# Layer norms' reciprocal square roots in an adaLN block (SSM and top-1 MoE): from ScalarE and VectorE to a power on GpSimd

## The chip, the cores and the metric

The kernel runs on one core of a Trainium2 chip. The metric is the device time in microseconds of one execution. Three executions of the kernel before took 237.08, 233.77 and 234.5 us; the median is 234.5.

## The reference

Four sequences of 1024 tokens with 128 channels pass through one block. Cut to what matters:

```python
mod = (silu(c) @ wmod).reshape(4, 6, 1, 128)       # sa, ca, ga, sb, cb, gb; ga, gb kept away from 0
h = layernorm(x) * (1 + ca) + sa                   # first layer norm, eps = 1e-5
# state space layer: Bu = h @ b_bar; h_t = h_{t-1} * a_bar + Bu_t; y = Re(hs @ C) + D*h
r = h + y
x = x + ga * (layernorm(r) * gamma + beta)         # second layer norm
h = layernorm(x) * (1 + cb) + sb                   # third layer norm
# top-1 mixture of 8 experts 128 -> 512 -> 128 with softmax weight
gate = softmax(h @ Wg + bg); e = argmax(gate)
x = x + gb * gate[e] * (silu(h @ W1[e] + b1[e]) @ W2[e] + b2[e])
```

All three layer norms divide by sqrt(var + 1e-5) over the 128 channels.

## The kernel before

One program for each engine is written by hand, and each engine runs its instructions in the order written; semaphores are the only thing between engines. A **group** is one sequence: 8 tiles of 128 tokens, so that a statistic of a group is a tile of 128x8. Groups go through a pipeline of rounds -1 to 5. In round r group r is in the scan and the second norm, group r-1 in the third norm and the gate, group r-2 in the choice of experts and the ranks, and group r+1 or r+2 in the first norm. After that, 39 expert tiles gather their rows, compute and scatter them; they need the rows that SP writes to DRAM from pay (last one behind weight(3)) and the tables of indices.

The norms before. First and third: VectorE takes `bn_stats` (L951) and five small instructions (L955 to L961) that give 4 times the variance in sm[4] or sm3[4]; the semaphore is stats1 or stats3. ScalarE takes the square root with scale 0.25 and bias eps (std_1 L526, gate3 L577). VectorE takes the reciprocal (ln1_end L971, ln3_end L1134), and for the first norm also the shift -mean/std (L973). ScalarE applies it: norm1 (L534), scale3 (L595, result hg). Second: ScalarE sums squares of the output of TensorE (spread2, L553), takes the root (L557), VectorE the reciprocal (L1116), and then gated (L1122), the normed and gated output.

Names on GpSimd, in the order of one round: readout (L420, two halves: state times table, which TensorE's mix reads), shift(r-2) (L459, two halves), residual(r+1) (L401), join(r) (L408, two halves: gated plus x, gives x2), and in round 1 split_b2 (L449, L452, three casts and two subtractions). On VectorE in one round: scan_part (L1104, scan L1109) first half, choose(r-2) (L1142 to L1163), scan_part second half, ln3(r-1), ranks(r-2) (L1178 to L1186 and eight one-hot compares L1190), ln3_end, ln2(r), ln1_end(r+2), weight(r-3). In round 4 choose(2) and ln3(3) come before ranks(2). join(r) waits for gated; ln3(r) waits for join(r). ScalarE's exponentials (L582) are each followed by a one-element square root (L584, and L619 once), which brings the table of the square root back ahead of its use.

Of the kernel before, what the change touches and what calls it, by code (L numbers as in the profile page):

```python
# [77 lines left out]
def adaln_block(nc, u, lnr, imag, B_mat, C_mat, D, gamma, beta, Wg, bg, W1, b1, W2, b2, c, wmod, out):  # L78
# [18 lines left out]
    with ctx:  # L97
        def sb(name, shape, dt=F32):
            return ctx.enter_context(nc.sbuf_tensor(name, shape, dt))

        def sem(name):
            return ctx.enter_context(nc.semaphore(name))
# [20 lines left out]
        iota_r = sb("iota_r", [P, NE])  # L123
        eps = sb("eps", [P, 1])
        quarter = sb("quarter", [P, 1])
        sign = sb("sign", [P, 1])
# [129 lines left out]

        stats1, std1, rstd1 = sem("stats1"), sem("std1"), sem("rstd1")
        xn_ready, xnT_ready, hT_ready = sem("xn_ready"), sem("xnT_ready"), sem("hT_ready")
        bh_ready, drive_ready, z_ready = sem("bh_ready"), sem("drive_ready"), sem("z_ready")
        xc_ready, std2, gated_ready = sem("xc_ready"), sem("std2"), sem("gated_ready")  # L260
        x2_ready, stats3, std3, rstd3 = sem("x2_ready"), sem("stats3"), sem("std3"), sem("rstd3")
        x2T_ps, x2T_ready = sem("x2T_ps"), sem("x2T_ready")
# [45 lines left out]
        def col(i):  # L308
            return cols[:, i:i + 1]
# [45 lines left out]
        def _(pool):  # L355
# [23 lines left out]
            s = step(nc.gpsimd.tensor_scalar(cent[:, :], ident[:, :], -1.0 / DM, None, ALU.add))  # L379
            pool.wait_ge(pool_step, s)  # L380
            nc.gpsimd.memset(ones_b[:, :], 1.0).then_inc(consts, 1)


# [7 lines left out]
            then(nc.gpsimd.tensor_scalar(b, a, ROUND, -ROUND, ALU.add, ALU.add))  # L391
            then(nc.gpsimd.tensor_tensor(a, a, b, ALU.subtract))
            then(nc.gpsimd.tensor_scalar(b, t, col(F2), None, ALU.mult))
            then(nc.gpsimd.tensor_tensor(a, a, b, ALU.add))
# [60 lines left out]
            def shift(g):  # L455
                for h in range(2):
# [4 lines left out]
                                            ALU.add).then_inc(h2_ready, 1)  # L461

            for r in ROUNDS[1:-1]:
                if there(r):
                    readout(r)
                if r == 0:
                    pool.wait_ge(modb_copied, 2)
                    residual(0)
                    pool.wait_ge(pool_step, later_constants())
                    join(0)  # L470
                if there(r - 2):
                    shift(r - 2)
                if there(r + 1):
                    s = residual(r + 1)
                    pool.wait_ge(pool_step, s)
                if there(r) and r > 0:
                    join(r)
                if r == 1:
                    split_b2()
                if r == NG:  # L480
                    shift(r - 1)
# [28 lines left out]
        def _(act):  # L510
# [12 lines left out]

            def std_1(g):
                act.wait_ge(stats1, g + 1)
                nc.scalar.activation(sm[:, g % 2, 5, :], sm[:, g % 2, 4, :], ACT.Sqrt, bias=eps[:, :],  # L526
                                     scale=0.25).then_inc(std1, 1)

            def norm1(g):
# [18 lines left out]
            def spread2(g):  # L548
                for h in range(2):
                    act.wait_ge(xc_ready, 2 * g + h + 1)  # L550
                    for t in range(TPH):
                        q = h * TPH + t
                        i = nc.scalar.activation(sq[:, q, :], xc_bank[h][:, t * P:(t + 1) * P], ACT.Square,  # L553
                                                 accum_out=sm2[:, g % 2, 0, q:q + 1])
                        step(i)
                act.wait_ge(act_step, act_n[0])
                nc.scalar.activation(sm2[:, g % 2, 1, :], sm2[:, g % 2, 0, :],  # L557
                                     ACT.Sqrt, bias=eps[:, :], scale=1.0 / DM).then_inc(std2, 1)

# [14 lines left out]

            def gate3(g):
                act.wait_ge(stats3, g + 1)
                nc.scalar.activation(sm3[:, g % 2, 5, :], sm3[:, g % 2, 4, :], ACT.Sqrt, bias=eps[:, :],  # L577
                                     scale=0.25).then_inc(std3, 1)

            def exponentials(g):  # L580
                act.wait_ge(lsh_ready, g + 1)
                nc.scalar.activation(lex[:, g % 2, :, :], lex[:, g % 2, :, :], ACT.Exp).then_inc(lex_ready, 1)  # L582
                if g + 1 < NG:
                    step(nc.scalar.activation(warm[:, g:g + 1], eps[:, :], ACT.Sqrt))  # L584

            def scale3(g):
                act.wait_ge(rstd3, g + 1)
                if g >= 2:
# [8 lines left out]

            std_1(0)
            norm1(0)
# [16 lines left out]
            for h in range(2):  # L616
                nc.scalar.activation(tab2[:, h * HALF:(h + 1) * HALF], banks[3 + h][:, :],
                                     ACT.Copy).then_inc(tab2_ready, 1)
            step(nc.scalar.activation(warm[:, NG:NG + 1], eps[:, :], ACT.Sqrt))  # L619

# [3 lines left out]

            std_1(1)
            act.wait_ge(modb_ps, 1)
# [6 lines left out]
            for r in ROUNDS[1:]:  # L633
# [6 lines left out]
                if r == 0:  # L640
                    modulate1(1)
                    for g in range(1, NG):
                        act.wait_ge(modb_ps, 2 + g)
                        copy_rows(g)
                if there(r - 1):
                    gate3(r - 1)
                if there(r + 2):
                    std_1(r + 2)
                if there(r - 1):
# [274 lines left out]
        def _(dve):  # L924
# [23 lines left out]
            def stats(g, s_in, six, small, what):  # L948
# [7 lines left out]
                step(V.tensor_tensor(m(1), q(1), q(4), ALU.subtract))  # L956
                step(V.tensor_tensor(m(2), q(2), q(5), ALU.add))
                after(n[0] - 1)
                step(V.tensor_tensor(m(3), m(1), m(1), ALU.mult))
                after()  # L960
                V.scalar_tensor_tensor(m(4), m(2), 4.0 / DM, m(3), ALU.mult, ALU.add).then_inc(what, 1)  # L961

# [6 lines left out]
            def ln1_end(g):  # L969
                dve.wait_ge(std1, g + 1)  # L970
                step(V.reciprocal(sm[:, g % 2, 6, :], sm[:, g % 2, 5, :]))  # L971
                after()
                V.scalar_tensor_tensor(sm[:, g % 2, 7, :], sm[:, g % 2, 0, :], -0.5, sm[:, g % 2, 6, :],  # L973
                                       ALU.mult, ALU.mult).then_inc(rstd1, 1)
# [138 lines left out]
            def ln2(g):  # L1113
                dve.wait_ge(std2, g + 1)
                dve.wait_ge(modb_copied, 1 if g == 0 else NG + 1)
                step(V.reciprocal(sm2[:, g % 2, 2, :], sm2[:, g % 2, 1, :]))  # L1116
                after()
                for t in range(TPG):
# [7 lines left out]
            def ln3(g):  # L1126
# [3 lines left out]
                stats(g, lambda t: pay[:, g * TPG + t, DM:2 * DM], st3, sm3, stats3)  # L1130

            def ln3_end(g):
                dve.wait_ge(std3, g + 1)
                V.reciprocal(sm3[:, g % 2, 6, :], sm3[:, g % 2, 5, :]).then_inc(rstd3, 1)  # L1134

# [69 lines left out]
            for r in ROUNDS[1:]:  # L1205
# [13 lines left out]
                if there(r - 2) and r < NG:  # L1219
                    ranks(r - 2)  # L1220
                if there(r - 1):
                    ln3_end(r - 1)
                if there(r):
# [140 lines left out]
```

## Time and profile before

| | us |
|---|---|
| median of three executions | 234.5 |
| lowest, highest | 233.77, 237.08 |
| span of the profiled execution | 237.1 |
| its own time | 237.08, the highest of the three |
| VectorE busy, GpSimd busy | 147.0, 138.8 |
| ScalarE busy | 126.0 |
| TensorE matmul busy | 166.8 |
| first gather of an expert tile | 124.3 |

The profile is of one execution. Busy time is a sum over all stages; the part up to 117 us holds the norms, the scan and the choice of experts, and the part behind 124 us the expert tiles. A busy time of one instruction includes what it stood still once it had begun, for instance for a port of the memory; an idle time ahead of an instruction is put down to whoever released it.

### The profile page before, as it was taken

Reading aid. Unit: us, or ns where it says so; the run is one execution under the profiler, and the core shown is the slowest. Engines: PE = TensorE matmul, PEld = TensorE weight load, DVE = VectorE, ACT = ScalarE, POOL = GpSimd, SP = SyncE. Lnnn points to the kernel's source line nnn. Section 1 sums busy time; section 2 is a strip of 40 time slices with the busy share of each in tenths; the row PEclk is TensorE's granted clock in tenths of the full one; section 3 lists DMA queues with packets and bytes.
Section 4 is the critical chain, followed back from the end, with each engine's and each line's share of the span. In section 5 each row is a group of like instructions: output and inputs, shape, how many; then the busy total and the mean of one; then the engine's idle time right before and its main releaser. Section 6 shows DMA issues by size and latency. Waiting matters only on the chain.

```text
span 237.1 us, 4194 instructions
## 1 busy us (share of the span) xinstructions
PE 166.8 (70%) x1059; PEld 137.1 (58%) x1060; DVE 147.0 (62%) x462; ACT 126.0 (53%) x392; POOL 138.8 (59%) x140
## 2 busy tenths in 40 slices
PE   0918499768566675660123999999999999989910
PEld 0505187257255454550122999998998888878810
DVE  3698992895999999789950244454544454444310
ACT  3494467863962554759500656566565555545500
POOL 6980264854757425714007577777777777777730
PEclk9999958797999689777555799999999999999975
DMA  4699700000039700321974523324333333334100
GB/s 124 158 313 336 226 0 1 0 3 0 1 90 164 105 0 1 110 69 66 297 173 115 151 76 112 96 84 107 102 98 89 91 110 96 89 104 108 33 4 0
DMA packets 23095, 23.13 MB, mean 98 GB/s; under 512 B 2960, under 2 KB 19526, under 8 KB 23080
## 3 DMA queue, kind: packets, MB, share of 16 engines
q1 hardware_dynamic: 19104, 12.77, 21.6%
q0 software_dynamic: 3744, 9.79, 14.8%
q10 hardware_dynamic: 232, 0.40, 0.6%
q8 instruction: 6, 0.10, 0.2%
q14 instruction: 9, 0.07, 0.1%
HBM read 14.54 MB, written 8.86 MB: 99 GB/s over the span
## 4 chain that ended last, share of the span: by engine, by line
DVE 26%; PE 25%; POOL 15%; issue 13%; DMA 7%; ACT 3%; POOLq 0%; DVEq 0%; SPq 0%; ACTq 0%
PE bank L892 7%; PE bank L876 7%; DVE state L1109 4%; POOL out_x L491 4%; POOL hg L486 4%; POOL hT L486 4%; DMA rows<-pay 3%; DVE st L951 3%; DVE OB L1190 3%; PE bank L755 2%; PE bank L757 2%; DVE drive L1104 2%; DMA hT<-rows,gidx_i 2%; DMA hg<-rows,gidx_i 1%; DVE gated L1122 1%
## 5 line engine op out<-in xcount | busy, mean ns | idle before, releaser
L673 ACT ACTIVATE xn<-bank,gated 128x128 f32<-128x128 f32 x156 | 44.6, 368 | 28.4 <-PE bank L876 28.4
L491 POOL DMA_INDIRECT out_x<-gated,sidx_i x39 | 40.1, 1027 | 14.4 <-issue 11.9
L892 PE MATMUL bank<-W2s,xn 128*128 x312 | 45.2, 288 | 0.0
L876 PE MATMUL bank<-gated 128*128 128x128 f32 x312 | 44.2, 287 | 0.0
L1299 DVE COPY gated<-W1s 128x516 f32 x39 | 19.3, 494 | 34.0 <-PE bank L876 20.5
L876 PEld LDWEIGHTS bank<-gated 128*128 128x128 f32 x312 | 39.5, 199 | 0.9 <-issue 0.4
L892 PEld LDWEIGHTS bank<-W2s,xn 128*128 128x128 f32 x312 | 37.7, 191 | 2.6
L486 POOL DMA_INDIRECT hg<-rows,gidx_i x20 | 19.9, 994 | 20.7 <-DMA rows<-pay 14.9
L420 POOL TENSOR_TENSOR tabs<-state,tabs 128x512 f32<-128x512 f32 x8 | 10.4, 1300 | 24.0 <-DVE state L1109 14.1
L666 ACT COPY gated<-bank 128x128 f32<-128x128 f32 x39 | 10.4, 267 | 23.9 <-PE bank L868 23.1
L486 POOL DMA_INDIRECT hT<-rows,gidx_i x19 | 18.8, 987 | 5.8 <-issue 5.2
L408 POOL TENSOR_TENSOR pay<-gated,x 128x512 f32<-128x512 f32 x8 | 10.0, 1266 | 16.6 <-DVE gated L1122 16.6
L755 PE MATMUL bank<-Dc,hT 128*128 128x128 f32 x64 | 15.1, 324 | 4.9 <-POOL tabs L420 4.9
L785 PE MATMUL bank<-rmat,x2T 128*128 128x136 f32 x64 | 12.2, 353 | 8.4 <-ACT hg L595 8.4
L785 PEld LDWEIGHTS bank<-rmat,x2T 128*128 128x128 f32 x64 | 11.2, 253 | 10.2 <-issue 10.2
L553 ACT ACTIVATE sq<-bank 128x128 bf16<-128x128 f32 x32 | 8.4, 278 | 15.3 <-PE bank L757 15.3
L755 PEld LDWEIGHTS bank<-Dc,hT 128*128 128x128 f32 x64 | 11.8, 230 | 5.7 <-POOL tabs L420 5.5
L1306 DVE SCALAR_TENSOR_TENSOR xn<-bank,hg 128x128 f32<-128x128 f32 x20 | 7.0, 350 | 12.8 <-PE bank L892 12.8
L757 PE MATMUL bank<-Cc,tabs 128*128 128x128 f32 x64 | 14.6, 316 | 0.0
L745 PE MATMUL bank<-hT,BT 128*128 128x512 f32 x16 | 11.8, 828 | 3.3 <-DVE drive L1104 3.1
L534 ACT ACTIVATE xn<-x,sm 128x128 f32<-128x128 f32 x32 | 12.7, 480 | 1.6 <-DVE sm L973 1.6
L459 POOL TENSOR_TENSOR pay<-hg,modb 128x512 f32<-128x512 f32 x8 | 10.0, 1274 | 5.5 <-ACT hg L595 5.5
(227 smaller groups left out, 316.1 us busy)
## 6 DMA issues: line engine op xcount, KB each, us to landing
rows<-pay SPq DMA_DIRECT2D x4, 1028.0 KB, 6.4
x<-in_L_attn_u SPq DMA_DIRECT2D x4, 512.0 KB, 5.4
W1s<-in_L_ffn_W SPq DMA_DIRECT2D x8, 256.0 KB, 6.2
W2s<-in_L_ffn_W SPq DMA_DIRECT2D x8, 256.0 KB, 6.0
rows<-modb SPq DMA_DIRECT2D x4, 512.0 KB, 9.9
out_x<-gated,sidx_i POOLq DMA_INDIRECT x39, 2.3
wm<-in_L_wmod ACTq DMA_DIRECT2D x1, 384.0 KB, 3.9
hg<-rows,gidx_i POOLq DMA_INDIRECT x20, 3.1
```

Source lines behind the costliest of these rows:

```text
L420: nc.gpsimd.tensor_tensor(z[:, g % 2, s], state[:, s], tab2[:, s], ALU.mult).then_inc(z_ready, 1)
L486: nc.gpsimd.indirect_dma_start(grow[j % GROW], None, rows, bass.IndirectOffsetOnAxis(ap=gidx_i[:, j:j + 1], axis=0)).then_inc(row_in[j % G ...
L491: nc.gpsimd.indirect_dma_start(out_rows, bass.IndirectOffsetOnAxis(ap=sidx_i[:, j:j + 1], axis=0), outb[j % 4], None, bounds_check=NTOK - ...
L534: i = nc.scalar.activation(xn[:, g % 2, t, :], x[:, g * TPG + t, :], ACT.Identity, bias=sm[:, g % 2, 7, t:t + 1], scale=sm[:, g % 2, 6, t: ...
L673: i = nc.scalar.activation(hid[j.mod2][:, k, :], banks[2 + j.mod2][:, k * P:(k + 1) * P], ACT.Silu, bias=w1t[j.mod2][:, DH + k:DH + k + 1])
L745: nc.tensor.matmul(bh_bank[:, :], BT[:, :], hT[:, g % 2, h * HALF:(h + 1) * HALF], start=True, stop=True).then_inc(bh_ready, 1)
L755: nc.tensor.matmul(xc_bank[h][:, t * P:(t + 1) * P], hT[:, g % 2, s:s + P], Dc[:, :], start=True, stop=False)
L757: i = nc.tensor.matmul(xc_bank[h][:, t * P:(t + 1) * P], z[:, g % 2, s:s + P], Cc[:, :], start=False, stop=True)
L785: i = nc.tensor.matmul(hg_bank(g, t // 2)[:, o:o + GW], x2T[:, g % 2, t * P:(t + 1) * P], rmat[:, g, :], start=True, stop=True)
L876: i = nc.tensor.matmul(banks[2 + j.mod2][:, k * P:(k + 1) * P], w1t[j.mod2][:, k * P:(k + 1) * P], hTt[j.mod2][:, :], start=True, stop=True)
L892: i = nc.tensor.matmul(banks[6 + j.mod2][:, 0:DM], hid[j.mod2][:, k, :], W2s[:, bass.ds(e, 1), k, :].rearrange("p o d -> p (o d)"), start= ...
L1299: V.tensor_copy(w1t[j.mod2][:, :], W1s[:, bass.ds(e, 1), :].rearrange("p o w -> p (o w)")).then_inc(w1t_ready, 1)
```

## The change

The reciprocal square root becomes one GpSimd instruction: `tensor_tensor` with the operation pow, of the variance (128x8) and a tile nhalf of -0.5. The first and third norms' statistics on VectorE now give the variance with eps in it: eps times 128 is added in the third small instruction, and the factors 4 and 1 become 1 and 0.25, in the same number of instructions. For the second norm ScalarE writes sum/128 + eps with Identity (semaphore var2). Roots, reciprocals and the four instructions that brought the table of the square root back are gone. scale3 waits for pow3 on GpSimd, ln1_end for pow1, ln2 for pow2.

```diff
+            s = step(nc.gpsimd.memset(nhalf[:, :], -0.5))
+            pool.wait_ge(pool_step, s)
             nc.gpsimd.memset(ones_b[:, :], 1.0).then_inc(consts, 1)
+            def rstd_1(g):
+                pool.wait_ge(stats1, g + 1)
+                nc.gpsimd.tensor_tensor(sm[:, g % 2, 6, :], sm[:, g % 2, 4, :], nhalf[:, :], ALU.pow).then_inc(pow1, 1)
+            def rstd_2(g):
+                pool.wait_ge(var2, g + 1)
+                nc.gpsimd.tensor_tensor(sm2[:, g % 2, 2, :], sm2[:, g % 2, 1, :], nhalf[:, :], ALU.pow).then_inc(pow2, 1)
+            def rstd_3(g):
+                pool.wait_ge(stats3, g + 1)
+                nc.gpsimd.tensor_tensor(sm3[:, g % 2, 6, :], sm3[:, g % 2, 4, :], nhalf[:, :], ALU.pow).then_inc(pow3, 1)
...
             then(nc.gpsimd.tensor_tensor(a, a, b, ALU.subtract))
+            rstd_1(0)
             then(nc.gpsimd.tensor_scalar(b, t, col(F2), None, ALU.mult))
...
+            rstd_1(1)
             for r in ROUNDS[1:-1]:
                 if there(r):
                     readout(r)
...
+                    rstd_1(2)
+                    rstd_2(0)
                     join(0)
+                if there(r - 1):
+                    rstd_3(r - 1)
                 if there(r - 2):
                     shift(r - 2)
+                if r == 1:
+                    rstd_1(3)
+                if there(r) and r > 0:
+                    rstd_2(r)
                 if there(r + 1):
                     s = residual(r + 1)
...
-            def std_1(g):
-                act.wait_ge(stats1, g + 1)
-                nc.scalar.activation(sm[:, g % 2, 5, :], sm[:, g % 2, 4, :], ACT.Sqrt, bias=eps[:, :],
-                                     scale=0.25).then_inc(std1, 1)
...
                 nc.scalar.activation(sm2[:, g % 2, 1, :], sm2[:, g % 2, 0, :],
-                                     ACT.Sqrt, bias=eps[:, :], scale=1.0 / DM).then_inc(std2, 1)
+                                     ACT.Identity, bias=eps[:, :], scale=1.0 / DM).then_inc(var2, 1)
...
-            def gate3(g):
-                act.wait_ge(stats3, g + 1)
-                nc.scalar.activation(sm3[:, g % 2, 5, :], sm3[:, g % 2, 4, :], ACT.Sqrt, bias=eps[:, :],
-                                     scale=0.25).then_inc(std3, 1)
...
-                if g + 1 < NG:
-                    step(nc.scalar.activation(warm[:, g:g + 1], eps[:, :], ACT.Sqrt))
...
-                act.wait_ge(rstd3, g + 1)
+                act.wait_ge(pow3, g + 1)
...
-                step(V.tensor_tensor(m(2), q(2), q(5), ALU.add))
+                step(V.scalar_tensor_tensor(m(2), q(2), DM * EPS, q(5), ALU.add, ALU.add))
...
-                dve.wait_ge(std1, g + 1)
-                step(V.reciprocal(sm[:, g % 2, 6, :], sm[:, g % 2, 5, :]))
-                after()
+                dve.wait_ge(pow1, g + 1)
...
-                dve.wait_ge(std2, g + 1)
+                dve.wait_ge(pow2, g + 1)
                 dve.wait_ge(modb_copied, 1 if g == 0 else NG + 1)
-                step(V.reciprocal(sm2[:, g % 2, 2, :], sm2[:, g % 2, 1, :]))
-                after()
...
-            def ln3_end(g):
-                dve.wait_ge(std3, g + 1)
-                V.reciprocal(sm3[:, g % 2, 6, :], sm3[:, g % 2, 5, :]).then_inc(rstd3, 1)
```

GpSimd, the rest of round 1 and the beginning of round 2, before. tabs is readout's output z, x residual's, pay join's or shift's.

```order
L420 TENSOR_TENSOR tabs<-state,tabs 128x512 [waits state_ready]
L401 TENSOR_TENSOR x<-x,gbeta 128x1024 [waits xn_ready]
L408 TENSOR_TENSOR pay<-gated,x 128x4x128 [waits gated_ready,pool_step]
L408 TENSOR_TENSOR pay<-gated,x 128x4x128 [waits gated_ready]
L449 CAST b2h<-b2w 8x128 [waits b2_in]
```

The same place in the change; its readout is L436, residual L417, join L424, the powers L388 (first norm), L392 (second), L396 (third).

```order
L436 TENSOR_TENSOR tabs<-state,tabs 128x512 [waits state_ready]
L396 TENSOR_TENSOR sm<-sm,nhalf 128x8 [waits stats3]
L388 TENSOR_TENSOR sm<-sm,nhalf 128x8 [waits stats1]
L392 TENSOR_TENSOR sm<-sm,nhalf 128x8 [waits var2]
L417 TENSOR_TENSOR x<-x,gbeta 128x1024 [waits xn_ready]
L424 TENSOR_TENSOR pay<-gated,x 128x4x128 [waits gated_ready,pool_step]
L424 TENSOR_TENSOR pay<-gated,x 128x4x128 [waits gated_ready]
L465 CAST b2h<-b2w 8x128 [waits b2_in]
```

Three powers, with waits for VectorE's statistics and ScalarE's var2, have come between readout and residual.

GpSimd in round 2, before:

```order
L420 TENSOR_TENSOR tabs<-state,tabs 128x512 [waits state_ready]
L459 TENSOR_TENSOR pay<-hg,modb 128x4x128 [waits hg_ready] x2
L401 TENSOR_TENSOR x<-x,gbeta 128x1024 [waits xn_ready]
L408 TENSOR_TENSOR pay<-gated,x 128x4x128 [waits gated_ready,pool_step]
L408 TENSOR_TENSOR pay<-gated,x 128x4x128 [waits gated_ready]
```

and in the change, where shift is L475:

```order
L436 TENSOR_TENSOR tabs<-state,tabs 128x512 [waits state_ready]
L396 TENSOR_TENSOR sm<-sm,nhalf 128x8 [waits stats3]
L475 TENSOR_TENSOR pay<-hg,modb 128x4x128 [waits hg_ready] x2
L392 TENSOR_TENSOR sm<-sm,nhalf 128x8 [waits var2]
L417 TENSOR_TENSOR x<-x,gbeta 128x1024 [waits xn_ready]
L424 TENSOR_TENSOR pay<-gated,x 128x4x128 [waits gated_ready,pool_step]
L424 TENSOR_TENSOR pay<-gated,x 128x4x128 [waits gated_ready]
```

Shift now stands behind a wait for the third norm's statistics of group 1, and residual behind one for the second norm's sum of squares of group 2.

ScalarE in rounds 3 and 4, before (hg is scale3, lex the exponentials, x2T the transposed copy):

```order
L595 ACTIVATE hg<-bank,sm 128x136 x8
L582 ACT_TABLE_LOAD
L582 ACTIVATE lex<-lex 128x64
L584 ACT_TABLE_LOAD
L584 ACTIVATE warm<-eps 128x1
L572 ACTIVATE x2T<-bank 128x512 x2
```

and in the change:

```order
L608 ACTIVATE hg<-bank,sm 128x136 x8
L597 ACTIVATE lex<-lex 128x64
L592 ACTIVATE x2T<-bank 128x512 x2
L608 ACTIVATE hg<-bank,sm 128x136 x8
L597 ACTIVATE lex<-lex 128x64 x2
```

Both loads and the one-element root are gone from between the exponentials and the next copy.

## Rows read from the trace of the kernel before

**Rows 1.** The page, busy time of each engine, share of the span, instructions

```profile
PE 166.8 (70%) x1059; PEld 137.1 (58%) x1060; DVE 147.0 (62%) x462; ACT 126.0 (53%) x392; POOL 138.8 (59%) x140
```

**Rows 2.** The page, chain that ended last, by engine

```profile
DVE 26%; PE 25%; POOL 15%; issue 13%; DMA 7%; ACT 3%; POOLq 0%; DVEq 0%; SPq 0%; ACTq 0%
```

**Rows 3.** Chain in time, 60 to 96 us: start us, length us, what

```profile
68.27 1.29 DVE state L1109
...
72.17 1.23 DVE sm L956
73.40 2.30 DVE sm L957
...
77.22 1.22 DVE OB L1190 x7
...
78.65 0.05 DVE gated L1122
...
88.47 1.66 DVE st L951 x8
...
93.93 1.22 DVE OB L1190 x7
```

**Rows 4.** Groups by line, ScalarE: busy us, mean ns, idle before

```profile
L582 ACT ACT_TABLE_LOAD x4 | 5.1, 1283 | 0.1
L584 ACT ACT_TABLE_LOAD x3 | 3.8, 1283 | 0.1
L577 ACT ACTIVATE sm<-sm,eps 128x8 f32<-128x8 f32 x4 | 1.2, 292 | 3.7 <-DVE sm L961 3.7
```

**Rows 5.** Waits: us in total, times, longest

```profile
DVE sm L1116 <- ACT sm L557: 4.1, 1, 4.1
DVE sm L1134 <- ACT sm L577: 2.7, 2, 2.3
```

**Rows 6.** Timeline, GpSimd: start us, us, instruction, idle before

```profile
53.95 2.34 POOL L401 TENSOR_TENSOR x<-x,gbeta 128x1024 f32<-128x1024 f32 x1
60.72 2.49 POOL L408 TENSOR_TENSOR pay<-gated,x 128x512 f32<-128x512 f32 x2 [4.43 <-DVE gated L1122]
63.16 1.21 POOL L449 CAST b2h<-b2w 8x128 bf16<-8x128 f32 x1
...
66.14 1.34 POOL L420 TENSOR_TENSOR tabs<-state,tabs 128x512 f32<-128x512 f32 x1
...
70.87 2.50 POOL L459 TENSOR_TENSOR pay<-hg,modb 128x512 f32<-128x512 f32 x2
73.32 2.35 POOL L401 TENSOR_TENSOR x<-x,gbeta 128x1024 f32<-128x1024 f32 x1
...
106.96 2.50 POOL L459 TENSOR_TENSOR pay<-hg,modb 128x512 f32<-128x512 f32 x2 [5.45 <-ACT hg L595]
```

**Rows 7.** Timeline, ScalarE and VectorE in round 1

```profile
58.61 0.30 ACT L557 ACTIVATE sm<-sm,eps 128x8 f32<-128x8 f32 x1
...
59.45 2.16 DVE L1122 SCALAR_TENSOR_TENSOR gated<-bank,sm,modb 128x128 f32<-128x128 f32 x8
...
62.65 1.65 DVE L1109 TENSOR_TENSOR_SCAN state<-cols,drive 128x512 f32<-128x512 f32 x1
```

**Rows 8.** Timeline, GpSimd, a short instruction

```profile
37.89 0.15 POOL L441 IOTA iota_r<- 128x8 f32 x1
```

**Rows 9.** Timeline, VectorE, window 107.3 to 108.1

```profile
107.04 1.26 DVE L1190 TENSOR_SCALAR OB<-iota_b,rmod 128x128 f16<-128x128 f16 x1
```

**Rows 10.** Chain in time, 96 to 130 us

```profile
100.41 1.20 DVE lwk L1149
...
106.71 3.46 DVE OB L1190 x8
...
117.30 6.75 DMA rows<-pay
```

**Rows 11.** Timeline, VectorE, first statistics

```profile
10.44 0.47 DVE L961 SCALAR_TENSOR_TENSOR sm<-sm 128x8 f32<-128x8 f32 x1
```

More of the change, by code:

```diff
@@ L124, in adaln_block @@
         eps = sb("eps", [P, 1])
+        nhalf = sb("nhalf", [P, TPG])
         quarter = sb("quarter", [P, 1])
@@ L255, in adaln_block @@
         ssm_mats = sem("ssm_mats")
-        stats1, std1, rstd1 = sem("stats1"), sem("std1"), sem("rstd1")
+        stats1, pow1, rstd1 = sem("stats1"), sem("pow1"), sem("rstd1")
         xn_ready, xnT_ready, hT_ready = sem("xn_ready"), sem("xnT_ready"), sem("hT_ready")
         bh_ready, drive_ready, z_ready = sem("bh_ready"), sem("drive_ready"), sem("z_ready")
-        xc_ready, std2, gated_ready = sem("xc_ready"), sem("std2"), sem("gated_ready")
-        x2_ready, stats3, std3, rstd3 = sem("x2_ready"), sem("stats3"), sem("std3"), sem("rstd3")
+        xc_ready, var2, pow2, gated_ready = sem("xc_ready"), sem("var2"), sem("pow2"), sem("gated_ready")
+        x2_ready, stats3, pow3 = sem("x2_ready"), sem("stats3"), sem("pow3")
         x2T_ps, x2T_ready = sem("x2T_ps"), sem("x2T_ready")
@@ L596, in scale3 @@
                                          scale=sm3[:, g % 2, 6, t:t + 1]).then_inc(hg_ready, 1)
-            std_1(0)
             norm1(0)
@@ L618, in _ @@
                                      ACT.Copy).then_inc(tab2_ready, 1)
-            step(nc.scalar.activation(warm[:, NG:NG + 1], eps[:, :], ACT.Sqrt))
             def copy_rows(g):
@@ L623, in copy_rows @@
                                      ACT.Copy).then_inc(modb_copied, 1)
-            std_1(1)
             act.wait_ge(modb_ps, 1)
@@ L644, in _ @@
                         copy_rows(g)
[L645 to L648, printed above, removed]
                 if there(r - 1):
@@ L956, in stats @@
                 step(V.tensor_tensor(m(1), q(1), q(4), ALU.subtract))
-                step(V.tensor_tensor(m(2), q(2), q(5), ALU.add))
+                step(V.scalar_tensor_tensor(m(2), q(2), DM * EPS, q(5), ALU.add, ALU.add))
                 after(n[0] - 1)
-                step(V.tensor_tensor(m(3), m(1), m(1), ALU.mult))
+                step(V.scalar_tensor_tensor(m(3), m(1), 0.25, m(1), ALU.mult, ALU.mult))
                 after()
-                V.scalar_tensor_tensor(m(4), m(2), 4.0 / DM, m(3), ALU.mult, ALU.add).then_inc(what, 1)
+                V.scalar_tensor_tensor(m(4), m(2), 1.0 / DM, m(3), ALU.mult, ALU.add).then_inc(what, 1)
             def ln1(g):
@@ L1220, in _ @@
                     ranks(r - 2)
-                if there(r - 1):
-                    ln3_end(r - 1)
                 if there(r):
```

## The prediction

> **What bounds the kernel now.** Read the busy line of the page first: no engine is above 70% [rows 1], so no engine's total is the bound, and the order of waits decides. The chain that ended last gives VectorE 26%, TensorE 25%, GpSimd 15% and ScalarE 3% [rows 2]. The last 113 us are the expert tiles, which the change does not touch; they begin after the last rows<-pay transfer, which is issued at 117.3 us [rows 10]. So the question is when the first 117 us end. In the chain of rounds 1 to 3 nearly every piece is VectorE's or GpSimd's [rows 3]. Two pieces there are far too long for their shape: a subtraction and an addition of 128x8 (L956, L957) take 1.23 and 2.30 us. Beside them GpSimd runs shift (L459, two halves, 2.50 us) and residual (L401, 2.35 us) [rows 6]. Each VectorE instruction ends just when one GpSimd instruction ends, and exactly one gets in between two of them. The eight one-hot compares of L1190, 1.22 us for seven when GpSimd is idle, take 3.46 us at 106.71 beside two halves of shift, and a single one of them 1.26 us [rows 3, 6, 9, 10]. It works the other way too: the scan L1109 (1.29 us free) asked at 62.65, waited for the second half of join and ended at 64.30, and GpSimd's cast, asked for at 63.16, took 1.21 us because of it [rows 3, 6, 7]. **VectorE's path is therefore its own work plus every GpSimd instruction that it meets while it works.**
>
> The Trainium skill says the same as a rule (SBUF — State Buffer, Who interferes with whom): the two engines share a port pair under an exclusive lock, taken by VectorE with two inputs in SBUF or in a two-port mode and by any GpSimd instruction that reads SBUF, held for the whole instruction. The rows above agree, for adds. By that rule a power holds VectorE for its whole time, and the sum is the one below, +3.6; if it held it only as long as an add of its size would run, the sum would be +0.8.
>
> **ScalarE's part.** Eight table loads of 1.28 us go: three of the four exponential ones, the three of L584, and the single ones of L526 and L619, which read the same [rows 4]; with the eight square roots of L526 and L577 (0.3 each) and four warm-ups that is some 13 us off ScalarE. I cost this at nothing: ScalarE has 3% of the chain, and the loads stand behind hg, before x2T of the next round, while VectorE works. Where the cover matters is VectorE's waits for ScalarE's roots: 4.1 us (L1116, round 0) and 2.7 us (L1134, twice) [rows 5]. The first is a wait for the squares of the output of TensorE and remains. Of the second 2.3 us is round 1, where the wait for var2 takes its place; 0.4 us, in the tail, is gained. In the chain scale3 of round 3 also stands behind the reciprocal, which stands behind the compares; with the power early this gives about 1.0 us.
>
> **VectorE's part.** Twelve reciprocals go. Where they are on the path two of them fill the 0.2 us from the last compare (78.44) to gated (78.65) [rows 3]. The two statistic edits change forms, not counts.
>
> **GpSimd's part: twelve powers, 128x8, and their place.** No row shows a power. Below, the nearest row is a 128x8 instruction without inputs, 0.15 us; above, the add of 128x512, half of 2.50 or 1.25 us, which would mean that one power costs 64 adds [rows 8, 6]. I take 0.5 us: software arithmetic of some ten steps on 8 columns, nearer the low end; call it p. More costly is where they stand. In round r GpSimd now waits for the statistics (power 3) ahead of shift, and for var2 (power 2) ahead of residual(r+1). Times below are those of the profiled execution, before -> after.
>
> Prologue. GpSimd waits for the first statistics rather than starting L393; so L961 no longer takes 0.47 us [rows 11] but 0.17. Power, then the shift value: -0.7+p, and GpSimd's angles end 1 us later against a slack of some 4 us. With some stalls moved I write 0 at p = 0.5.
> Round 0. Power 2 costs p where root and reciprocal cost 0.5; but the group-2 power is already done, so ln1_end no longer waits for ScalarE. The scan of group 1 then meets no residual and is 1.9 us early, yet its statistics (L955 to L957) now meet residual, readout and rmat, three instructions, where they met one. Second scan: +0.4.
> Round 1. var2 at 58.9 -> 59.3, power until 59.8, gated 59.45 -> 59.9 [rows 7]. Residual(2), which ran at 53.95 under a wait, now stands behind that power: 59.85 to 62.2. Join starts at 62.25 instead of 60.72 - lets the scan in between its halves (1.1 us) - and ends at 65.85 instead of 63.21 (60.72 + 2.49). The five b2 instructions (2.0 us) and readout follow: 66.14 -> 67.95 [rows 6]. VectorE's choose meets join's second half (1.1), the casts (0.5) and readout (1.3), where it met readout alone: the second scan, 68.27 -> 70.35, **+2.1**.
> Round 2. Before, from that scan's end (69.56) to gated (78.65) 9.1 us, 4.1 of them stalls. After: statistics free, 2.4 us; then power 0.5, shift 2.5, power 0.5, residual 2.35 one behind the other on GpSimd, and VectorE's ranks (five small instructions, eight compares) get one instruction in between each: 2.4 + 0.1 + 5.85 + seven compares 1.2 = 9.7 us. **+0.6**, in sum +2.7.
> Round 3, with no residual: before 6.9 us (statistics from 88.47, the last compare at 95.15, the reciprocals behind it [rows 3]), after 2.4 + 0.1 + 3.5 + 1.4 = 7.4. +0.5, in sum +3.3.
> Tail. Choose and statistics of the last groups lose their stalls with shift(2) (two instructions, the longer 1.20 us where one takes 0.23 [rows 10]; 1.65 us in all) and ScalarE's wait of 1.0, but choose then begins under join's second half and gives 1.0 back: -1.6. But shift(2) and shift(3) then run back to back, 5.0 us, over ranks: power 0.5, 5.0, seven compares 1.2, with 0.3 of small ones ahead, against 3.46 of compares and some 1.6 of small ones before. +1.9, **in sum +3.6**. From there to 117.3 nothing changes.
>
> Eight of the twelve powers are on this path (prologue 1, rounds 0 and 1 one each, rounds 2 and 3 two each, tail 1), so each 0.1 us of p is 0.8 us: p = 0.15 gives +0.8, p = 1.25 gives +9.6. The profiled execution has 237.1 us as its span and 237.08 as its time, so nothing lies around it, and it is the slowest of the three; the median is 234.5. I add the difference to the median: 234.5 + 3.6 = **238.1 us**.
>
> **Rivals.**
> A, the stalls vanish instead of moving. GpSimd is quiet during the statistics, and VectorE is through the ranks before shift matters (the lock going to the engine that is working, not alternating). Round 2 then takes 6.05 us instead of 9.1, round 3 6.05 instead of 6.9, the tail loses 1.6 and 2.1 us of stalls, against +2.1 from round 1: -5.5, 229.0 us. For it: the 4.1 us of round 2 are the largest stall of all, and they do go. Against it: the single compare of 1.26 us between two halves [rows 9]. I give it 0.27, between 227.5 and 232.
> B, the power is dear: from p = 0.65, where +4.8 passes 2%, to 1.25. One mechanism, GpSimd's queue, with VectorE and the scans behind it; at p = 1.0, 242.1 us. Nothing in the rows excludes it. 0.20.
> C, the power costs several times the bound, or each first use does: above 244.1. 0.06.
> The forecast, p from 0.15 to 0.65, 235.3 to 239.3 us, has 0.47. That the change does not do what it says is no case: in the order the loads and the roots are gone.
>
> **The numbers.** Within 2% (4.7 us, about what this kernel's runs tell from no change) is 229.8 to 239.2. A lies below 229.8 in somewhat more than half of its cases: faster 0.15. B and C and the edge of the forecast: slower 0.27. The rest, 0.58, is no change. The range that leaves out C and the lower half of A's faster part is 229.0 to 244.0.
>
> **What would show it.** In the profile after: twelve GpSimd instructions sm<-sm, whose mean is p. ScalarE with five table loads and some 113 us busy. The counterparts of L955 to L957 near 0.2 in the statistics of group 1 and later; the compares of rounds 2 and 3 with single ones of 0.5 us and more. Residual(2) behind power 2, and readout of round 2 about 2 us late. If seven compares stay at 1.22 us, A holds; if the powers are above 0.65, B. The forecast also falls if TensorE's granted clock changes in mix of round 1, which ran partly at the lower level and is on the chain, or if the lock's turns come out otherwise: the sum has some thirty of them, each worth up to 1.3 us.

## The result, and the profile after

The changed kernel takes 242.38 us (median of four executions, 241.18 to 244.84) against 235.47 us for the kernel before in the same series (233.77 to 237.08). Executions fall into a fast and a slower state, and ratios here are of fast ones alone, which leaves out the 244.84: 1.026, interval 1.020 to 1.033. Run again on another chip it gave 243.04 against 238.97, ratio 1.020 [1.015, 1.025]. So it is 2.0 to 2.6% slower, some 5 to 6 us. The forecast of 238.1, +3.6, had the sign and was 1 to 3 us short; the time lies inside 229.0 to 244.0. The weightiest class, "within 2%" (0.58), ended at 239.2: the first series lies beyond it, in "slower", which had 0.27, and the second on its edge.

A figure told ahead of the prediction is doubtful: in every later run the time of the profiled execution is 1.7 to 2.3 us above its span (here 241.38 and 239.6), so that the span of 237.1 shown for the kernel before hardly belongs to an execution of 237.08. The forecast adds a difference to the median and is not moved by this.

The page of the changed kernel, busy time and chain by engine:

```profile
PE 164.8 (69%) x1059; PEld 133.7 (56%) x1060; DVE 145.4 (61%) x450; ACT 112.8 (47%) x372; POOL 160.2 (67%) x153
...
POOL 26%; DVE 22%; PE 19%; issue 14%; DMA 7%; ACT 1%; POOLq 0%; DVEq 0%; SPq 0%; ACTq 0%
```

Against [rows 1, 2]: ScalarE is 13.2 us lighter and has 1% of the chain instead of 3%; GpSimd is 21.4 us heavier and has 26% of the chain instead of 15%. The twelve powers are nearly all of that (groups by line: busy us, mean ns of one, idle time before):

```profile
L388 POOL TENSOR_TENSOR sm<-sm,nhalf 128x8 f32<-128x8 f32 x4 | 6.6, 1658 | 3.7 <-DVE sm L967 3.6
L396 POOL TENSOR_TENSOR sm<-sm,nhalf 128x8 f32<-128x8 f32 x4 | 6.6, 1648 | 7.2 <-DVE sm L967 7.2
L392 POOL TENSOR_TENSOR sm<-sm,nhalf 128x8 f32<-128x8 f32 x4 | 6.6, 1642 | 0.0
```

One power of 128x8 takes 1.65 us, and L392, the one that gated waits for, never finds GpSimd idle before it (0.0). In the waits of the changed kernel (us in total, times, longest) gated now waits for it in all four rounds:

```profile
DVE gated L1124 <- POOL sm L392: 12.8, 4, 5.3
```

The timeline of GpSimd in rounds 1 and 2 (start us, us, instruction, idle before) shows how:

```profile
56.68 1.65 POOL L396 TENSOR_TENSOR sm<-sm,nhalf 128x8 f32<-128x8 f32 x1 [1.09 <-DVE sm L967]
58.30 1.64 POOL L388 TENSOR_TENSOR sm<-sm,nhalf 128x8 f32<-128x8 f32 x1
59.90 1.64 POOL L392 TENSOR_TENSOR sm<-sm,nhalf 128x8 f32<-128x8 f32 x1
61.50 2.35 POOL L417 TENSOR_TENSOR x<-x,gbeta 128x1024 f32<-128x1024 f32 x1
63.92 3.40 POOL L424 TENSOR_TENSOR pay<-gated,x 128x512 f32<-128x512 f32 x2
...
69.32 1.30 POOL L436 TENSOR_TENSOR tabs<-state,tabs 128x512 f32<-128x512 f32 x1
...
75.15 1.65 POOL L396 TENSOR_TENSOR sm<-sm,nhalf 128x8 f32<-128x8 f32 x1 [1.10 <-DVE sm L967]
76.77 2.51 POOL L475 TENSOR_TENSOR pay<-hg,modb 128x512 f32<-128x512 f32 x2
79.23 1.65 POOL L392 TENSOR_TENSOR sm<-sm,nhalf 128x8 f32<-128x8 f32 x1
```

In round 1 three powers stand in one queue: that of the third norm of group 0, of the first norm of group 3, and of the second norm of group 1, which gated needs. Behind them come residual (L417), join (L424) and readout (L436, 3.2 us later than in [rows 6]). In round 2 gated's power stands behind shift's two halves (L475).

VectorE in round 2 of the changed kernel, same columns:

```profile
74.42 0.17 DVE L961 TENSOR_TENSOR sm<-st 128x8 f32<-128x8 f32 x1
74.51 0.16 DVE L962 TENSOR_TENSOR sm<-st 128x8 f32<-128x8 f32 x1
...
75.28 0.22 DVE L1178 TENSOR_REDUCE rank<-rk 128x8 f32<-128x64 f32 x1
75.54 0.17 DVE L1180 TENSOR_SCALAR rdiv<-rank 128x8 f32<-128x8 f32 x1
75.74 0.17 DVE L1182 TENSOR_SCALAR rdiv<-rdiv 128x8 f32<-128x8 f32 x1
75.95 0.17 DVE L1184 SCALAR_TENSOR_TENSOR rmod<-rdiv,rank 128x8 f32<-128x8 f32 x1
76.15 3.50 DVE L1188 TENSOR_SCALAR OB<-iota_b,rmod 128x128 f16<-128x128 f16 x8
```

The statistics that stalled at L956 and L957 in [rows 3] are free, and the compares of L1190 are stretched in their place, as the forecast had it: stalls moved, they did not vanish. But the instructions from 75.15 to 76.80 run at full speed **beside a power**, L1184 with its two inputs among them. That is the place where the sum was built wrongly.

### The profile page after: what moved, and what is told of

Read it like the earlier page. It is cut to its first block, busy times and chain, and to the rows that moved or that the text cites. A ratio compares the mean times of both kernels' runs of the same rounds, so it can differ in the third digit from the quotient of the medians.

```text
span 239.6 us, 4174 instructions
## 1 busy us (share of the span) xinstructions
PE 164.8 (69%) x1059; PEld 133.7 (56%) x1060; DVE 145.4 (61%) x450; ACT 112.8 (47%) x372; POOL 160.2 (67%) x153
## 4 chain that ended last, share of the span: by engine, by line
POOL 26%; DVE 22%; PE 19%; issue 14%; DMA 7%; ACT 1%; POOLq 0%; DVEq 0%; SPq 0%; ACTq 0%
PE bank L898 7%; PE bank L882 7%; POOL out_x L516 4%; POOL hg L511 4%; POOL hT L511 4%; DVE st L957 3%; DVE state L1113 3%; POOL sm L392 3%; DMA rows<-pay 3%; DVE gated L1124 3%; DVE OB L1188 2%; POOL sm L396 2%; POOL pay L475 2%; POOL x L417 2%; DMA hT<-rows,gidx_i 2%
## 5 line engine op out<-in xcount | busy, mean ns | idle before, releaser
L436 POOL TENSOR_TENSOR tabs<-state,tabs 128x512 f32<-128x512 f32 x8 | 10.2, 1281 | 16.0 <-DVE state L1113 11.1
L761 PE MATMUL bank<-Dc,hT 128*128 128x128 f32 x64 | 14.2, 307 | 5.8 <-POOL tabs L436 5.8
L1124 DVE SCALAR_TENSOR_TENSOR gated<-bank,sm,modb 128x128 f32<-128x128 f32 x32 | 8.6, 342 | 12.8 <-POOL sm L392 12.8
L761 PEld LDWEIGHTS bank<-Dc,hT 128*128 128x128 f32 x64 | 10.9, 213 | 6.9 <-POOL tabs L436 6.7
L424 POOL TENSOR_TENSOR pay<-gated,x 128x512 f32<-128x512 f32 x8 | 11.8, 1499 | 2.6 <-DVE gated L1124 2.5
L763 PE MATMUL bank<-Cc,tabs 128*128 128x128 f32 x64 | 13.6, 297 | 0.0
L1302 DVE SCALAR_TENSOR_TENSOR xn<-bank,hT 128x128 f32<-128x128 f32 x19 | 6.7, 351 | 10.1 <-PE bank L898 9.9
L1188 DVE TENSOR_SCALAR OB<-iota_b,rmod 128x128 f16<-128x128 f16 x24 | 12.6, 597 | 0.1
```

What stands on the lines that cost most here:

```text
L761: nc.tensor.matmul(xc_bank[h][:, t * P:(t + 1) * P], hT[:, g % 2, s:s + P], Dc[:, :], start=True, stop=False)
L763: i = nc.tensor.matmul(xc_bank[h][:, t * P:(t + 1) * P], z[:, g % 2, s:s + P], Cc[:, :], start=False, stop=True)
L1124: V.scalar_tensor_tensor(gated[:, g % 2, t, :], xc_bank[h][:, q * P:(q + 1) * P], sm2[:, g % 2, 2, t:t + 1], modb[:, g, 3, :], ALU.mult, A ...
L1188: step(V.tensor_scalar(OB[:, g * TPG + t, :], iota_b[:, :], rmod[:, g % 2, t:t + 1], None, ALU.is_equal))
L1302: V.scalar_tensor_tensor(y2[j.mod2][:, :], banks[6 + j.mod2][:, 0:DM], grow[j.mod8][:, 2 * DM:PAY], grow[j.mod8][:, PAY:ROW], ALU.mult, AL ...
```

## The experiments

Three theories. **Queue:** a power costs only by GpSimd's queue, where a wait ends on it, and the count of such places is small. **Port:** a power stops VectorE as an addition does, so nearly each one lies on the path. **Order:** the new places of the operations cost, whatever a power takes. All figures "above before" are against runs of the kernel before on the same chip.

**The same places, a cheap operation.** All twelve powers become multiplications by a tile of ones; the norms are then not scaled.

```
-  nc.gpsimd.tensor_tensor(sm.., sm.., nhalf, ALU.pow)
+  nc.gpsimd.tensor_tensor(sm.., sm.., ones,  ALU.mult)
```

> The changed kernel with every power replaced by a multiplication of the same two tiles (nhalf filled with 1.0), in the same places with the same waits; the norms are therefore not scaled. Theory P (the price of a power, 1.65 us each, is what costs): the time falls to about that of the kernel before, 235 to 237 us, as the sum gave for a power of 0.15 us (+0.8). Theory Q (the places in GpSimd's queue and the stalls that they move cost, whatever stands there): 240 us or more. Theory A (quiet statistics were worth it but for the price): below 233 us.

Measured: 236.42 us, ratio 0.997 [0.994, 0.9995]. A multiplication takes 0.20 us (mean 204 ns), and with it the new order is no dearer than the old one, by a hair better. So the new order, together with the relief of ScalarE that comes with it, costs nothing in sum (this run does not part the two), and the whole loss is the 1.45 us by which a power is longer than a multiplication. Between the timelines of this kernel and the changed one the loss is 5.6 us (table below), as much as four powers, not eight. In round 2 this kernel shows where a power even helps. Its chain of waits there (start us, us, what):

```profile
71.17 0.23 DVE rank L1178
...
71.42 1.09 DVE rdiv L1180
...
72.54 1.20 DVE rdiv L1182
...
73.76 0.18 DVE rmod L1184
```

GpSimd was in shift from 71.20, and the two small instructions waited for its halves. In the changed kernel they run under the power, which keeps shift away for 1.65 us.

**One norm at a time.** The power for one norm, the old root and reciprocal for the other two; in the code the calls of the other two `rstd_` functions go and their `Sqrt` and reciprocal come back:

```
 # first norm only
-  if there(r - 1): rstd_3(r - 1)
-  if there(r) and r > 0: rstd_2(r)
+  (Sqrt on ScalarE, reciprocal on VectorE for norms 2 and 3)
```

> The kernel before with the first norm alone by power; second and third keep root and reciprocal. Theory P: its power of group 0 is on the path in the prologue (+1.5 us in the profile after), that of group 2 stands ahead of join in round 0 where GpSimd waits for gated anyway, that of group 3 is hidden in round 1: +1 to +2.5 us. If only queue order counted, 0.

> The kernel before with the second norm alone by power. Theory P: four powers, each straight ahead of gated: +1.2 us each (1.65 against root and reciprocal of 0.5), with residual(2) behind the one of round 1, so +4 to +7 us: the costliest of the three. Theory Q: +2 to +3, from residual(2) alone.

> The kernel before with the third norm alone by power, ahead of shift. Theory P: GpSimd's queue has slack ahead of gated in rounds 2 and 3 (4.3 us each), so 1.65 us and shift fit; only the tail loses: -1 to +1.5 us. Theory Q: +2 to +4, since shift comes behind the statistics in three rounds.

Measured: first norm alone 239.26, ratio 1.007 [1.002, 1.011]; second 238.88, 1.006 [1.002, 1.010]; third 237.66, 0.9995 [0.995, 1.004]. First and third are as the queue theory had them; the second is not: +4 to +7 us were expected, as the costliest of the three, and it is +1.4. Its timeline tells why. Alone, its powers find GpSimd idle and wait there for var2 (idle before it 1.9, 3.7, 1.2 and 2.1 us), where in the changed kernel they stand behind others; up to gated it costs 1.5, 0.4 and 1.4 us in rounds 0, 1 and 3, and in round 2, where residual(3) no longer meets the statistics, the stretch is 1.3 us shorter than in the kernel before. The three together make 1.2%, the change 2.0 to 2.6%. The parts do not seem to add up to the whole, as if the powers cost more when they share the queue; with an interval of some 0.45% to either side of each part this is a hint, which the kernel with wide powers below had to test.

**The price of a power by itself.** On the kernel before, powers and a multiplication on spare tiles behind GpSimd's last work ahead of the gathers, and the kernel before itself on that chip:

```
+  tensor_tensor(pw[:, 0:n], pb[:, 0:n], nhalf, ALU.pow)   # n = 1, 8, 16, 32
+  tensor_tensor(pw[:, 0:8], pb[:, 0:8], nhalf, ALU.mult)
```

> The kernel before, with four powers and one multiplication added on GpSimd in the stretch where it waits for the rows (109.5 to 124 us): a power of 128x1, 128x8, a multiplication of 128x8, a power of 128x16 and one of 128x32. Theory L (a power's time grows with its columns): 0.3, 1.65, 0.15, 3.2 and 6.3 us. Theory F (a fixed cost): 1.65 for each power. The longest runs beside VectorE's small two-input instructions. If a power holds the shared port for its whole time, one of these takes up to 6 us; if not, they keep their 0.2 us. The time of the kernel should stay that of before.

> The kernel before once more, for a second profile on the chip of the other runs. If the profile shown ahead of the prediction is typical, the last rows<-pay transfer is issued at 117.3 us within 0.5 us and the span is about 1.8 us below the time.

Timeline of the first of the two, GpSimd, and below it what VectorE did beside its longest power:

```profile
108.04 0.60 POOL L502 TENSOR_TENSOR pw<-pb,nhalf 128x1 f32<-128x1 f32 x1
108.72 1.66 POOL L504 TENSOR_TENSOR pw<-pb,nhalf 128x8 f32<-128x8 f32 x1
110.45 0.20 POOL L506 TENSOR_TENSOR pw<-pb,nhalf 128x8 f32<-128x8 f32 x1
110.74 2.98 POOL L508 TENSOR_TENSOR pw<-pb,nhalf 128x16 f32<-128x16 f32 x1
...
113.79 6.00 POOL L511 TENSOR_TENSOR pw<-pb,nhalf 128x32 f32<-128x32 f32 x1
```

```profile
115.57 0.43 DVE L1290 TENSOR_TENSOR tabs<-drive,iota_t 128x624 f16<-128x624 f16 x1
115.92 1.39 DVE L1293 TENSOR_SCALAR OB<-iota_b,rmod 128x128 f16<-128x128 f16 x8
117.22 0.48 DVE L1290 TENSOR_TENSOR tabs<-drive,iota_t 128x624 f16<-128x624 f16 x1
117.61 0.48 DVE L1296 TENSOR_TENSOR ecmp<-tend,iota_k 128x312 f32<-128x312 f32 x1
```

L506 is the multiplication. A power takes some 0.4 us and 0.15 to 0.19 us for each column more; eight compares beside it take 1.39 us, where eight beside shift took 3.46 [rows 10]. The kernel before itself gave 238.21, with its span at 236.1; it serves as the first column of the table below. Its last rows<-pay is issued at 116.07, not within 0.5 us of 117.3 as expected: gated of round 1 starts at 58.20, in [rows 7] at 59.45, with TensorE's granted clock at 0.98 of the full 2.4 GHz from 50 to 58 us (mean of the stretch) against 0.79 there.

**The change again, with more runs.**

> The changed kernel again, on the chip of the other runs and beside the same runs of the kernel before. Theory P: the ratio to the kernel before is that to the cheap variant (0.9966) plus four to five powers' 1.5 us: 1.022 to 1.030, and the last rows<-pay is issued at 121 us.

Measured: 1.020 [1.015, 1.025], as above, a little under the 1.022 to 1.030 expected; the last rows<-pay is issued at 120.50. Its gated of round 1 starts at 61.00, in the first profile at 61.57.

**Each power twice as wide.** Eight spare columns beside the eight, read by nothing, at the same places:

```
-  sm[:, g % 2, 6, :]                            # 128x8
+  sm[:, g % 2, 6:8, :] as one row of 16         # 128x16
```

> The changed kernel with every power over 16 columns instead of 8 (the eight spare columns hold ones or old values and are read by nothing), at the same places in the queue. A power of that width was measured alone at 2.98 us, so each of the twelve is about 1.33 us longer. Theory 'four on the path' (only about four powers delay the end, as the step from multiplications to powers gave 5.6 to 6.2 us at 1.45 us each): about 5 us above the changed kernel, ratio to the kernel before 1.035 to 1.05. Theory 'eight on the path' (the count in my sum, as if every power held VectorE or stood ahead of the work the end waits for): 10.6 us above it, ratio 1.06 to 1.075. Theory 'mostly hidden, order is what costs': under 2 us above it, ratio under 1.03.

Measured: 254.77 us, ratio 1.076 [1.069, 1.083]. That is 13 us above the changed kernel (spans 253.0 and 240.0) for 1.27 us more in each power. By the time alone the expectation of eight powers (10.6 us, up to 1.075) is missed by a hair and lies within the interval; by the timelines, which have 13.45 us, neither four nor eight is the count: it grows with the price. The length of each stretch, in us, up to the start of an instruction of VectorE (its start read from the timelines of four kernels; gated(r) is that of round r, the last row ends at stk, the table ahead of the gathers; the first and third kernel ran on one chip):

| stretch | before | multiplications | powers 128x8 | powers 128x16 |
|---|---|---|---|---|
| to wgp (prologue) | 18.17 | 18.22 | 19.71 | 20.96 |
| to gated(0) | 22.25 | 22.35 | 22.49 | 25.83 |
| to gated(1) | 17.78 | 16.86 | 18.80 | 22.58 |
| to gated(2) | 19.20 | 19.84 | 19.35 | 21.87 |
| to gated(3) | 16.72 | 16.51 | 18.74 | 21.24 |
| to stk (tail) | 18.67 | 17.81 | 18.13 | 18.19 |
| sum | 112.79 | 111.59 | 117.22 | 130.67 |

From the third column to the fourth, divided by 1.27: one power in the prologue, 2.6 in round 0, 3.0, 2.0 and 2.0 in rounds 1 to 3, none in the tail, 10.6 in all. From the second to the third, divided by 1.45: 1.0, 0.1, 1.3, -0.3, 1.5, 0.2, in all 3.9. With the first profile of the changed kernel in place of the second (23.03 us up to gated(0), 117.78 in all) the counts are 10.1 and 4.3. Round 1 shows why. In that first profile ScalarE's var2 and GpSimd's queue become ready at the same moment:

```profile
59.51 0.30 ACT L577 ACTIVATE sm<-sm,eps 128x8 f32<-128x8 f32 x1
```

It ends at 59.81, and the two powers ahead of gated's let it start at 59.90: at 1.65 us each they fit just into the wait that was there before, and only the third shows. In the second profile, the one of the table, var2 is there a little earlier:

```profile
58.35 0.30 ACT L577 ACTIVATE sm<-sm,eps 128x8 f32<-128x8 f32 x1
59.33 1.64 POOL L392 TENSOR_TENSOR sm<-sm,nhalf 128x8 f32<-128x8 f32 x1
```

It ends at 58.65, so that 0.7 us of the queue show beside the third power. Wider, all three show whole or nearly so. GpSimd in round 1 of the wide kernel, then VectorE's compares in its round 3:

```profile
60.70 2.91 POOL L398 TENSOR_TENSOR sm<-sm,nhalf 128x16 f32<-128x16 f32 x1 [1.11 <-DVE sm L972]
63.57 2.90 POOL L390 TENSOR_TENSOR sm<-sm,nhalf 128x16 f32<-128x16 f32 x1
66.44 2.90 POOL L394 TENSOR_TENSOR sm<-sm,nhalf 128x16 f32<-128x16 f32 x1
...
104.21 2.91 POOL L398 TENSOR_TENSOR sm<-sm,nhalf 128x16 f32<-128x16 f32 x1 [1.10 <-DVE sm L972]
```

```profile
63.66 0.30 ACT L579 ACTIVATE sm<-sm,eps 128x8 f32<-128x8 f32 x1
...
105.20 1.39 DVE L1193 TENSOR_SCALAR OB<-iota_b,rmod 128x128 f16<-128x128 f16 x8
112.48 2.16 DVE L1129 SCALAR_TENSOR_TENSOR gated<-bank,sm,modb 128x128 f32<-128x128 f32 x8 [5.88 <-POOL sm L394]
```

var2 ends at 63.96 and waits 2.5 us for its power. The eight compares lie wholly inside the power of 104.21 and take 1.39 us, not 3.48: the port theory falls, the queue theory stands, though with a count that is not small once the waits are used up and depends on the price.

**Only the second norm's powers cheap; only the very first power cheap.**

```
 # in rstd_2 (all groups)         # in rstd_1 (group 0 only)
-  nhalf, ALU.pow                -  nhalf, ALU.pow
+  ones, ALU.mult                +  ones, ALU.mult
```

> The changed kernel with the power of the second norm alone replaced by a multiplication by 1.0 (0.20 us; the second norm's output is then not scaled by the root); the powers of the first and third norm remain. If the second norm's powers in rounds 1 and 3, straight ahead of gated, carry most of the cost, this takes 2.5 to 4 us off the changed kernel: ratio to the kernel before 1.004 to 1.012. If each norm carries a third, about 1.8 us off: 1.013. If the second norm's powers are hidden behind others (the third norm's, in one queue): nothing off, 1.02.

> The changed kernel with only the very first of the twelve powers (first norm, group 0, in the prologue) replaced by a multiplication by 1.0, so that this group's first norm is not scaled by its root; the other eleven remain. If the prologue's power is on the path to the end whole, 1.4 to 1.5 us off the changed kernel: ratio 1.013 to 1.015. If the slack of round 0 takes it up, nothing off: 1.02. My prediction's step put the prologue at 0 with a power of 0.5 us, one whole power on the path.

Measured: 239.45, 1.011 [1.005, 1.016] for the first; 240.78, 1.019 [1.013, 1.025] for the second. The second norm's powers carry about half of the loss: stk starts at 114.36 instead of the 117.22 of the table, 2.9 of the 5.6 us that lie between powers and multiplications. Rounds 1 and 3 give back 1.4 and 2.1 us, and round 2 takes 0.8: with no long power between shift and residual, residual meets the compares, and eight of them take 5.63 us instead of 3.49. For the very first power the times decide nothing: 1.4 us is 0.6%, as much as the interval reaches to either side. Its timeline does decide: gated starts at 40.84, 59.66, 79.01 and 97.75 against 42.20, 61.00, 80.35 and 99.09, 1.34 to 1.36 us earlier in each round and at stk (115.87) as well. What the prologue loses is never given back.

**Without powers, a better order.** From the profile before: GpSimd's additions are moved off the stretches in which VectorE is on the path. Residual(1) goes behind residual(2) in round 1, residual(3) waits for the compares of round 2, and the third norm's end goes ahead of the compares.

```
+  if r == 1: residual(2); s = residual(1)
+  if r == 2: pool.wait_ge(ranked, 1); s = residual(3)
...
+  if g + 2 < NG: ln3_end(g + 1)        # ahead of the OB compares
```

> The kernel before without any power, but with three instructions out of VectorE's way: residual(1) moved behind residual(2) into the wait for gated of round 1, residual(3) into the wait for gated of round 2 (behind the compares, by a new semaphore), and ln3_end ahead of the compares in rounds 2 and 3. If the stalls of VectorE at the shared port are what bounds the first 117 us, 1.4 us come from the scan of group 1, 1.2 from the statistics of round 2 and 1.0 from scale3: the ratio is 0.985 (0.980 to 0.992). If they are not, 1.00.

Measured: 235.89, ratio 0.987 [0.981, 0.993], as expected. In its timeline the compares of round 2 are all but free and residual(3) starts as the last one ends (columns as above):

```profile
73.67 1.34 DVE L1197 TENSOR_SCALAR OB<-iota_b,rmod 128x128 f16<-128x128 f16 x8
75.09 2.35 POOL L401 TENSOR_TENSOR x<-x,gbeta 128x1024 f32<-128x1024 f32 x1 [3.04 <-DVE OB L1197]
```

**And group 2's compares moved as well,** beside those of group 3 behind the last shift, with the last group's weights ahead of them:

```
-  for t in range(TPG):               +  for t in range(TPG if g < 2 else 0):
...
-      for t in range(TPG):           +      for t in range(-TPG, TPG):
...
+  weight(NG - 1)                       # ahead of the token compares
```

> The kernel before, without any power, in a new order: as the kernel that moves residual(1) and residual(3) behind work that VectorE needs and takes the third norm's end ahead of the compares (measured at 0.987), and besides the one-hot compares of group 2 moved into the tail beside those of group 3, off the stretch in which shift runs on GpSimd, and the last group's weights moved ahead of the token compares. If the compares of round 2 cost 3.5 us only because shift's halves interrupt them, 2 to 3 us come off the rounds, and the tail gives some back: 0.96 to 0.98. If rows<-pay of the tail is not what the expert tiles wait for, or the compares merely move, no change from 0.987.

Measured: 233.24, ratio 0.983 [0.977, 0.990], just short of the 0.96 to 0.98 expected. In the tail all sixteen together take less than the eight beside shift did [rows 10]:

```profile
111.30 2.69 DVE L1283 TENSOR_SCALAR OB<-iota_b,rmod 128x128 f16<-128x128 f16 x16
```

From gated(3) to the first gather there are 26.0 us (91.25 to 117.29), in the version ahead of it 28.6 (92.64 to 121.24). There the gather waited for rows<-pay, here for the last table of indices (sidx_i, L1301), which fits the weights' new place; this run does not part the two moves. That gated(3) itself comes 1.4 us earlier is not the edit: up to gated(0), where both kernels are alike, it is 1.5 us ahead, at a granted clock of 0.84 from 30 to 41 us against 0.69. The times of the two versions come from different chips, and their intervals overlap, so that the second step is a gain in the timeline and not shown in the time; that the last version beats both kernels is.

## Why the prediction was right in sign and short in size

- **The price of a power.** Taken as 0.5 us, with 1.25 as the upper end; it is 1.65, outside the bounds, between rival B's end and the "several times the bound" of rival C. The step that failed is the bound "from both sides by the nearest rows": a row of a short instruction without inputs and a row of additions did not bound another function, whose time grows by 0.15 to 0.19 us with each column. The largest row of the same engine is a bound only for the same kind of work.
- **The rate, eight powers on the path, 0.8 us for 0.1 of p.** Wrong twice. It is not eight here but four, and it is not a constant. By the rate the measured price would have given 0.8 + 12.0 = +12.8 us, 247.3, above the range. Price too low and count too high met near the truth: that the time fell inside the range is in part luck. Behind the count stood the belief that a power holds VectorE, and a reading of round 1 that saw one power ahead of gated, where three stand in one queue, two of them hidden as long as they fit under the wait for var2.
- **The rule of the Trainium skill (SBUF — State Buffer, Who interferes with whom), held for the whole instruction.** The rows of shift, residual and join agree with it, and did again after. The powers do not: eight compares run in 1.39 us inside one of 2.91. Here the measurement decides. The bold sentence of the prediction, VectorE's own work plus every GpSimd instruction that it meets, is too wide for additions as well: the eight statistics of L951 take 1.64 to 1.66 us beside them, and the changed kernel's (L957) take 1.64 us with GpSimd idle too.
- **Stalls move, they don't vanish (so not rival A, which had 0.27).** Right: the third norm's statistics of group 1 and later are free, and the compares take 3.50, 3.48 and 5.59 us in rounds 2, 3 and the tail. That it cost so little is the term that was missing: the small ranks instructions run in the shadow of power 3.
- **Round by round.** The difference that the prediction summed, against the one measured between two profiles of one chip: second scan of round 0 (+0.4, +1.0), of round 1 (+2.1, +3.8), gated of round 2 (+2.7, +3.0), gated of round 3 (+3.3, +5.0), end of the tail (+3.6, +4.4 at stk). The prologue, put at 0, is +1.5 (1.15 of it by the price, 1.65 in place of 0.5); round 0 without it gave 0.5 back, where +0.4 was written (0.4 of the difference is TensorE's clock, see below); round 1 was too small by the price, round 2 (+0.6 written, -0.9 measured) too large by the port, round 3 too small by 1.4 us. A small slip stands in the sum itself: the terms of round 2 add up to 9.55 us, not 9.7.
- **ScalarE at nothing.** The relief came as told (13.2 us less, five table loads left, 1% of the chain). What it was worth is not shown by itself: the kernel with multiplications has the same relief and the new order, and gains 0.3% by both together.
- **Rival B** (GpSimd's queue, with a dear power) names the mechanism that holds; its price ended at 1.25.

What stays open: TensorE's granted clock in rounds 0 and 1 differs from profile to profile (0.70 from 30 to 41 us in the kernel before, 0.84 in the changed one, 0.69 in those with multiplications and wide powers). From wgp to the second scan of group 0, with no power on the way, the four kernels of the table take 11.95, 12.05, 11.54 and 11.94 us; so the changed kernel comes out 0.4 to 0.5 us short there, its 0.1 of a power in round 0 is nearer 0.4, and the 2.6 nearer 2.3. In the kernel before, the two profiles differ by 1.3 us from gated(0) to gated(1) (19.08 and 17.78). The totals, four and ten, stand; single stretches of rounds 0 and 1 are that rough.

## What to carry to other kernels

Before work goes to an idle engine, price the very operation there by a run of its own, and list what already stands in that engine's queue between the producer and the consumer: the cost is not count times price but price times the number in the queue, less the wait that was there anyway, and it bends where the wait is used up. Test that by making the operation twice as long, since a cheaper one only shows the flat part. And do not count on a relief of an engine that is off the chain: here 13.2 us less on ScalarE did not pay for the powers.

## What the hardware showed

- A power on GpSimd takes 0.60, 1.66, 2.98 and 6.00 us for 1, 8, 16 and 32 columns of 128 partitions; a multiplication of 8 columns takes 0.20.
- During a power VectorE is not held: eight compares take 1.39 us and two-input operations of 128x8 take 0.17, as with GpSimd idle. During additions and multiplications of 128x512 its compares and its small operations with SBUF inputs are, its `bn_stats` are not (eight in 1.64 us either way), and one instruction of VectorE passes between two of GpSimd, even one as small as 128x8 (1.09 and 1.20 us instead of 0.17).
- A long instruction on GpSimd that does not hold VectorE keeps away for that time the next one that would: under the power of 75.15 (1.65 us) L1180 and L1182 take 0.17 us each, beside shift 1.09 and 1.20.
